# ScalarE's first q/k copy a unit later, the residual's x in unit 14 of the body ahead, and the sums of squares in two halves

## The chip, the cores and the metric

One Trainium2 chip, and one of its cores: TensorE (PE), VectorE (DVE), ScalarE (ACT), GpSimd (POOL) and SyncE (SP) with its DMA queue. The metric is the device time of one execution in microseconds (us), median of the runs. A change of 0.5%, some 2.9 us here, is about what a measurement of this kernel can tell from no change.

## The reference

A sandwich of two residual steps over x of 8 batches of 512 tokens and 128 channels, float32. The first step is attention with 16 heads of 8 channels, followed inside by a small MLP; the second is a mixture of 8 experts of which each token takes two.

```python
x = x + layernorm(attn(layernorm(x)))
x = x + layernorm(moe(layernorm(x)))

def attn(x):                                    # x: [8, 512, 128]
    xn = rms_norm(x, ln1_w)
    q, k, v = (xn @ W for W in (Wq, Wk, Wv))    # 16 heads of 8
    q, k = (t * rsqrt(sum(t*t, -1) + 1e-6) for t in (q, k))
    s = (einsum('bqhd,bkhd->bhqk', q, k) + rel_bias[bucket]) * scale
    p = softmax(where(causal, s, -1e6))
    y = einsum('bhqk,bkhd->bqhd', p, v) @ Wo + x
    return relu(rms_norm(y, ln2_w) @ W1) @ W2 + y

def moe(x):                                     # 4096 tokens
    top_w, top_idx = top_k(softmax(x @ router_w.T), 2)
    h = silu(x @ gate_w[e].T) * (x @ up_w[e].T)           # 352 wide
    return sum of top_w * (h @ down_w[e].T) over the two experts of a token
```

## The kernel before

The work runs in bodies. Bodies 0 to 7 each do the attention of one batch in 20 units (unit = 5 × group of four heads + u). A unit is a block of scores on PE (`scores`), one `Exp` of 128x1024 on ScalarE (`exp_unit`), the multiplication by the table of position factors on VectorE or GpSimd (`mul`), and the product with v on PE (`pv01`, `pv23`, `pv4`). `scores(n)` waits for the exponential of unit n-2, since there are two score buffers. `pv23` of a group is issued in unit 1 of the group that follows and waits for VectorE's product of the group's unit 2; `pv4` is issued in unit 2 and waits for that of unit 4.

Beside these units, each body does two more things. It *prepares* a batch that comes later: `xar` normalises x, `pre_xt` transposes it, `pre_qk` projects q and k in two halves of two tiles each, and ScalarE copies each half out of the one buffer M0 and squares it (`pre_copy` with k = 1 and 2: one `Copy` into QK and one `Square` into SQ, 128x512 each). VectorE then sums the squares over the 8 channels of a head (`norm_sums`), ScalarE makes first guesses of the inverse roots (`root_seeds`), and VectorE finishes and applies them. And it *finishes* the batch before: output projection (`wo`, where VectorE adds XA, the residual's x, which ScalarE's `xa` makes in four instructions of 128x128), MLP, layer norm (`ln`, `xstat`, `xb` on VectorE) and routing. Bodies 8 and 9 run the experts' tiles, 40 of them early, beside what is left of the attention's finish.

Each engine runs its own list in order. Where a step stands in a list is written out by hand: the dictionaries `PE_AT`, `ACT_AT`, `DVE_AT` and `POOL_AT` (lines 43 to 50) give the unit of each step. A negative unit is counted back from the end of the body, so -4 is unit 16, -3 is 17, -2 is 18. Steps of the preparation at negative units stand in bodies 0 to 5 (for batches 2 to 7). Within a unit the list of the code's loop decides. On ScalarE the order in a unit is: copies of expert weights (from unit 15 of body 6), the exponential, `root_seeds`, `pre_copy` of v, `xar`, `pre_copy` of xt, qk0 and qk1, `xa`, `out_bank`, and the rest. On VectorE it is: the unit's multiplication, `norm_sums`, `norm_roots`, `norm_apply`, routing, the post-processing `post`, and at the end `ln`, `xstat` and `xb`. `ln` and `xstat` stand in unit 16 (`xstat` in 17 of body 7), `xb` in 19. In the odd bodies from 3 on (`takes`), VectorE also does the multiplication of units 6, 11 and 16 that GpSimd does elsewhere, as GpSimd scatters rows there.

`m0_free` counts the uses of M0, six per batch; its count 6b+2 is reached by the `Square` of the first q/k half and 6b+3 by that of the second. `pre_qk` of the second half on PE waits for the first of these, as both halves use the same buffer.

Of the kernel before, what the change touches and what calls it, by code (L numbers as in the profile page):

```python
# [41 lines left out]

PE_AT = (dict(val=1, turn0=4, turn1=8, xt=-5, qk0=-4, qk1=-2, rx=3, logits=4, vsum=1, o0=3, o1=3, yt=5, wo=6, zt=7, h0=8, h1=9, h2=10, h3=10, ffn_a=12, ffn=13, count=6, peel00=5, peel01=6, peel10=9, peel11=10),
    dict(rx=0, logits=1, vsum=0, count=3, o0=1, o1=2, yt=3, wo=5, zt=6, h0=7, h1=7, h2=7, h3=7, ffn_a=8, ffn=8))
ACT_AT = (dict(val=2, seed=1, xt=-6, qk0=-5, qk1=-2, out0=12, out1=1, rx=2, rexp=6, yt=4, ysq=12, zt=7, h0=8, h1=9, h2=10, h3=10, xb2=3, part0=4, half0=4, last0=6, part1=8, half1=9, last1=10, xar=-7, xa=1),
    dict(out1=0, rx=0, xb2=2, rexp=3, yt=4, zt=6, ysq=6, h0=6, h1=6, h2=7, h3=7, xa=3))
DVE_AT = (dict(norm0=-3, norm1=1, norm2=1, lg=2, top2=3, top2b=3, vsum=0, o0=1, o1=1, wo=4, ffn=13, astat=13, place=5, place2=6, tab0=6, tab1=6, tab2=9, ln=16, xstat=16, xb=19),
    dict(lg=1, top2=1, top2b=2, vsum=0, place=3, place2=3, tab0=4, tab1=17, tab2=21, o0=1, o1=2, wo=5, ffn=8, astat=9, ln=12, xstat=13, xb=15))
POOL_AT = (dict(far=9, yroot=11, aroot=14, xroot=19, sc0=5, sc1=10, sc2=13, sc3=17, sc4=22, sc5=22, sc6=23, sc7=23),
    dict(yroot=6, aroot=9, xroot=13, sc0=3, sc1=4, sc2=4, sc3=5, sc4=5, sc5=6, sc6=7, sc7=8))  # L50
# [21 lines left out]
def block_kernel(nc, x_d, ln1_d, wq_d, wk_d, wv_d, rel_d, scale_d, wo_d, ln2_d, w1_d, w2_d,  # L72
                 router_d, gate_d, up_d, down_d, out_d):
    NB, S, D = x_d.shape
    BUCKETS, H = rel_d.shape
    DH = D // H
    HID = w1_d.shape[1]
    E, I, _ = gate_d.shape
    T = S // P
# [23 lines left out]
    with ExitStack() as ctx:  # L103
# [19 lines left out]
        SQ = arena[:, WALL0 + 5632:WALL0 + 6656].rearrange("p (t c) -> p t c", t=T)  # L123
# [26 lines left out]
        SS = sb("SS", [P, T * 2 * H])  # L150
# [111 lines left out]
        m0_full, m0_free = sem("m0_full"), sem("m0_free")  # L262
# [4 lines left out]
        ss_rdy = sem("ss_rdy")  # L267
# [59 lines left out]
        USES0 = 6  # L327
# [670 lines left out]
        def _(act):  # L998
# [125 lines left out]
            PRE = ACT_AT[0]  # L1124
# [23 lines left out]
            for b in range(NB + 2):  # L1148
                at = ACT_AT[b >= NB]
                for n in positions(b):  # L1150
                    for i in lots_at(*divmod(NU * b + n - 1, NU)):
                        act.wait_ge(wt_full, i + 1)
                        if i == NHI:
                            act.wait_ge(pv_done, 3 * GROUPS * (NB - 1))
                            for m in range(2):
                                act.wait_ge(parts_out[m], 16 * NB)
                        copy_lot(act.copy, i)
                    if b < NB:
                        exp_unit(b, n)
                    if b == NB and n == 0:  # L1160
                        evac_x(0, 0)
                        step(0, 0)
                    if b == 0 and n in TABLE_AT:
                        exp_table(TABS // 2 + TABLE_AT.index(n))
                    if 1 <= due(PRE["seed"], b, n) < NB:
                        root_seeds(due(PRE["seed"], b, n))
                    if 1 <= due(PRE["val"], b, n) < NB:
                        pre_copy(due(PRE["val"], b, n), 3)
                    for m in range(2):
                        if 1 <= due(PRE[f"part{m}"], b, n) < NB:  # L1170
                            first_part(due(PRE[f"part{m}"], b, n), m)
                        if 1 <= due(PRE[f"half{m}"], b, n) < NB:
                            second_part(due(PRE[f"half{m}"], b, n), m)
                        if 1 <= due(PRE[f"last{m}"], b, n) < NB:
                            third_part(due(PRE[f"last{m}"], b, n), m)
                    if 2 <= due(PRE["xar"], b, n) < NB:
                        xar(due(PRE["xar"], b, n))
                    for k, name in enumerate(("xt", "qk0", "qk1")):
                        if 2 <= due(PRE[name], b, n) < NB:
                            pre_copy(due(PRE[name], b, n), k)  # L1180
                    if 1 <= b <= NB:
                        c = b - 1
                        if n == at["xa"]:
                            xa(c)
                    if b < NB and n == at["out0"]:
                        out_bank(b, 0)
                    if n == at["out1"] and 1 <= b <= NB:
                        out_bank(b - 1, 1)
                    if n == at["ysq"] and 1 <= b <= NB:
                        act.wait_ge(*drained(b, "wo"))  # L1190
                        if b >= 2:
                            act.wait_ge(yroot_rdy, b - 1)
                        for t in range(T):
                            ins = act.activation(A[:, t, :], Y[:, t, :], ACT.Square, accum_out=SSY[:, t:t + 1])
                        ins.then_inc(ssy_rdy, 1)
                    for k in uses(b):
                        if k in at and n == at[k]:
                            evac(b, k)
                    if b >= 2 and n == at["xb2"]:

                        act.wait_ge(xb_rdy, b - 1)
                        x2 = XB[b % 2]
                        act.activation(x2[:, :, 1, 0:D], x2[:, :, 0, 0:D], ACT.Copy).then_inc(xb2_rdy, 1)
                    if b % 2 and b >= 3 and n == at["rexp"]:
                        act.wait_ge(route_d, (b - 1) // 2)
                        act.activation(EX[:, :, :], EX[:, :, :], ACT.Exp).then_inc(route_e, 1)
                    for s in early_tile(b, n):
                        if s > 0:
                            step(s, s % RING)
# [39 lines left out]
        def _(dve):  # L1249
            steps = [0]  # L1250

            def link(ins):

                steps[0] += 1
                ins.then_inc(dve_step, 1)
                dve.wait_ge(dve_step, steps[0])
# [59 lines left out]
            link(dve.tensor_tensor_scan(CMR[:, 1:P], BR[:, P + 1:2 * P], BR[:, P + 1:2 * P], NEG, ALU.max, ALU.max))  # L1316
            dve.tensor_scalar(CMR, CMR, -1.0, None, ALU.mult).then_inc(bias_rows, 1)

            def norm_sums(b):

                dve.wait_ge(m0_free, USES0 * b + 3)
                link(dve.tensor_reduce(SS[:, :].rearrange("p (g h) -> p g h", h=H),  # L1322
                                       SQ[:, :, :].rearrange("p t c -> p (t c)").rearrange("p (g d h) -> p g h d", d=DH, h=H), AX, ALU.add))
                dve.tensor_scalar(SS[:, :], SS[:, :], KQ_EPS, None, ALU.add).then_inc(ss_rdy, 1)

            def norm_roots(b):

# [184 lines left out]
            x_moments(T, HX)  # L1512
            dve.wait_ge(x_in[1], 16)
            x_moments(HX, 2 * HX)
            norm_sums(0)
            norm_roots(0)
            norm_apply(0)
            for i in range(2, 4):
# [13 lines left out]
            dve.tensor_copy(TB[:, :], EROW[:, :])  # L1532
            ones_at_first(0)
            PRE = DVE_AT[0]
            if PRE["norm0"] < 0:
                norm_sums(1)
            for b in range(NB + 2):
                at = DVE_AT[b >= NB]
                for n in positions(b):
# [326 lines left out]
```

## Time and profile before

| what | value |
|---|---|
| median of 3 runs | 583.17 us (580.82 to 583.9) |
| the profiled execution | 581.4 us, of which 579.6 us is the span from its first to its last instruction |
| bodies 0 to 7 (attention) | about 42 to 368 us of the span |
| expert tiles | about 368 to 547 us |
| mean granted TensorE clock | 0.984 |

Times in the rows below are us from the span's start. A group's busy time is the sum of its instructions' durations; durations of neighbours overlap somewhat, as the next one starts before the last one's end is written. "idle" is the time for which an engine did nothing ahead of an instruction, with what ended it.

### The profile page before, as it was taken

What the parts mean: (1) busy time and instruction counts of PE and PEld (TensorE: products, weight loads), DVE (VectorE), ACT (ScalarE), POOL (GpSimd) and SP (SyncE); (2) the same over time, 40 slices, a digit from 0 to 9 for tenths busy, and PEclk for the clock granted to TensorE, in tenths of its full rate; (3) what the DMA queues carried; (4) which work ended last, traced back from release to release, by engine and by line L of the source; (5) the groups of instructions that cost most, each with busy time, mean ns of one, the idle gap of its engine ahead of it and who ended that gap; (6) DMA issues with size and microseconds to landing.
All of it is one profiled execution on the core that took longest, in us unless ns stands there. A gap on an engine that the chain in (4) does not pass through costs nothing.

```text
span 579.6 us, 14582 instructions
## 1 busy us (share of the span) xinstructions
PE 524.4 (90%) x4947; PEld 384.7 (66%) x4947; DVE 378.2 (65%) x1087; ACT 396.7 (68%) x884; POOL 353.9 (61%) x453
## 2 busy tenths in 40 slices
PE   6989899999899889898789899999999999999970
PEld 5655455556466456465456566697899999999830
DVE  6824584883985765998864886763766565555247
ACT  3488998888978788977788968564454555555325
POOL 6103635626529886437896636668858888876434
PEclk9999999999999999999999999999989999999985
DMA  7336323223214313213454630221212223321175
GB/s 198 81 124 173 110 83 101 70 79 102 75 45 133 100 61 112 80 39 124 112 160 131 152 95 25 71 56 57 61 52 70 66 75 87 91 79 38 34 290 145
DMA packets 47016, 55.62 MB, mean 96 GB/s; under 512 B 7376, under 2 KB 41056, under 8 KB 44784
## 3 DMA queue, kind: packets, MB, share of 16 engines
q1 hardware_dynamic: 42624, 45.76, 27.6%
q0 software_dynamic: 4320, 8.92, 4.7%
q8 instruction: 42, 0.69, 0.5%
q14 instruction: 30, 0.25, 0.1%
HBM read 36.27 MB, written 18.92 MB: 95 GB/s over the span
## 4 chain that ended last, share of the span: by engine, by line
PE 64%; DVE 16%; ACT 8%; issue 4%; DMA 3%; POOL 3%; DVEq 1%; SPq 0%; ACTq 0%; POOLq 0%
PE SC L862 15%; PE OA L739 9%; PE OA L872 7%; PE M L777 5%; PE M L813 4%; ACT arena L1006 3%; PE SC L721 3%; PE SC L725 2%; PE M L634 2%; DVE SS L1322 2%; PE SC L731 2%; PE M L653 1%; PE M L843 1%; PE M L853 1%; PE M L705 1%
## 5 line engine op out<-in xcount | busy, mean ns | idle before, releaser
L1006 ACT ACTIVATE arena<-SC 128x1024 f32<-128x1024 f32 x160 | 161.8, 1038 | 14.2 <-PE SC L726 11.9
L862 PE MATMUL SC<-arena 128*128 128x128 f32 (+1 forms) x852 | 107.2, 276 | 0.0
L862 PEld LDWEIGHTS SC<-arena 128*128 128x128 f32 (+1 forms) x852 | 99.7, 184 | 0.4 <-issue 0.3
L1752 POOL DMA_INDIRECT slots<-XBA,IDX x64 | 74.3, 1161 | 37.0 <-DVE IDX L1447 19.6
L739 PE MATMUL OA<-arena 128*32 128x256 f32 (+1 forms) x1536 | 88.9, 349 | 7.1 <-DVE arena L446 3.3
L1495 DVE TENSOR_TENSOR arena<-arena,SC 128x256 f32<-128x256 f32 (+1 forms) x142 | 43.7, 348 | 45.9 <-PE SC L862 39.7
L739 PEld LDWEIGHTS OA<-arena 128*32 128x32 f32 x1536 | 39.2, 109 | 44.5 <-issue 22.9
L445 POOL TENSOR_TENSOR arena<-arena 128x512 f32<-128x512 f32 x32 | 42.7, 1334 | 36.2 <-ACT arena L1006 35.9
L872 PE MATMUL OA<-arena 128*128 (+1 forms) x426 | 60.1, 277 | 3.3 <-DVE arena L1495 2.7
L438 POOL TENSOR_TENSOR arena<-arena 128x512 f32<-128x512 f32 x23 | 31.2, 1356 | 48.9 <-ACT arena L1006 48.9
L872 PEld LDWEIGHTS OA<-arena 128*128 128x128 f32 (+1 forms) x426 | 53.5, 192 | 4.6 <-issue 4.6
L1763 POOL DMA_INDIRECT ytok<-YSA,XGA x39 | 38.8, 994 | 26.1 <-ACT YSA L1109 18.5
L1355 DVE TENSOR_TENSOR arena<-arena 128x1024 f32<-128x1024 f32 x32 | 41.1, 1283 | 17.1 <-ACT arena L1006 17.1
L1503 DVE COPY arena<-arena 128x704 f32 x71 | 39.4, 555 | 16.7 <-issue 12.5
L1103 ACT ACTIVATE arena<-SC 128x256 f32<-128x256 f32 (+1 forms) x142 | 38.6, 324 | 15.9 <-PE SC L862 15.4
L438 DVE TENSOR_TENSOR arena<-arena 128x512 f32<-128x512 f32 x41 | 34.0, 832 | 18.9 <-ACT arena L1006 18.7
L725 PE MATMUL SC<-arena 72*128 72x384 bf16 x128 | 35.2, 329 | 6.5 <-ACT arena L1006 6.5
L721 PE MATMUL SC<-arena 72*128 72x512 bf16 x128 | 38.3, 380 | 2.3 <-ACT arena L1006 1.3
L1763 POOL DMA_INDIRECT ytok<-arena x32 | 33.2, 1039 | 11.7 <-POOL IDLE L1757 7.9
L445 DVE TENSOR_TENSOR arena<-arena 128x512 f32<-128x512 f32 x32 | 26.1, 816 | 18.3 <-ACT arena L1006 18.2
L1109 ACT ACTIVATE YSA<-OA,XGA 128x128 f32<-128x128 f32 x39 | 14.3, 367 | 31.5 <-PE OA L872 30.6
L1757 POOL MEMSET IDLE<- 128x128 f32 x103 | 27.1, 263 | 10.9 <-DVE IDX L1447 10.7
(254 smaller groups left out, 1073.9 us busy)
## 6 DMA issues: line engine op xcount, KB each, us to landing
arena<-parts SPq DMA_DIRECT2D x90, 192.0 KB
parts<-arena SPq DMA_DIRECT2D x16, 384.0 KB, 2.7
arena<-ytok SPq DMA_DIRECT2D x8, 512.0 KB, 6.7
XGA<-slots SPq DMA_DIRECT2D x39, 65.0 KB, 1.9
arena<-slots SPq DMA_DIRECT2D x32, 65.0 KB, 1.9
X<-in_L_attn_x SPq DMA_DIRECT2D x4, 512.0 KB, 5.2
out<-X SPq DMA_DIRECT2D x8, 256.0 KB, 2.4
arena<-parts SPq DMA_DIRECT2D x12, 96.0 KB
```

The lines of the kernel that those rows point to most:

```text
L438: return eng.tensor_tensor(v, v, tab, ALU.mult)
L445: return [eng.tensor_tensor(a, a, TAB[:, h0:h0 + 3:2, P:3 * P], ALU.mult), eng.tensor_tensor(z, z, TAB[:, h0:h0 + 3:2, P:2 * P], ALU.mult)]
L721: mm = pe.matmul(s[:, 512 * i:512 * i + 512], KS[0:ROWS, h, 0:P], QS[0:ROWS, h, :], start=True, stop=True)
L725: pe.matmul(s[:, 512 * i:512 * i + 384], KS[0:ROWS, h, P:2 * P], QS[0:ROWS, h, P:4 * P], start=True, stop=True)
L739: mm = pe.matmul(OA[32 * j:32 * j + 32, q0:q0 + n], vals[:, t, 32 * h:32 * h + 32], probs(j), start=first, stop=last, skip_group_check=True)
L862: mm = pe.matmul(SC[0:n, r % 2, 512 * m + P * c:512 * m + P * (c + 1)], WSEL[s % 4][:, I * m + i0:I * m + i0 + n], XGT[r % 2], start=True, ...
L872: mm = pe.matmul(OA[:, 0:P], HTB[r % 2][0:n, P * c:P * (c + 1)], WALL[0:n, bass.ds(off + 2 * I + P * c, P)], start=c == 0, stop=c == NIC - 1)
L1006: act.activation(EB[u], SC[:, n % 2, :], ACT.Exp).then_inc(exp_done, 1)
L1355: dve.tensor_tensor(e, e, TAB[:, heads, P:3 * P], ALU.mult).then_inc(mul_dve, 1)
L1495: ins = dve.tensor_tensor(HTB[r % 2][0:k, c0:c1], SGB[r % 2][0:k, c0:c1], SC[0:k, r % 2, 512 + c0:512 + c1], ALU.mult)
L1752: pool.indirect_dma_start(out=slots_d.ap(), out_offset=bass.IndirectOffsetOnAxis(ap=IDX[b // 2 % 2][:, k, T * r + t:T * r + t + 1], axis=0 ...
L1763: pool.indirect_dma_start(out=ytok_d.ap(), out_offset=bass.IndirectOffsetOnAxis(ap=XG[r][:, D + 1:D + 2].bitcast(I32), axis=0), in_=YS[r], ...
```

## The change

Three entries of ScalarE's list move, and one step of VectorE's is split:

- qk0 (copy and square of the first q/k half) goes from unit 15 to unit 16, behind that unit's exponential instead of ahead of it. PE's projection stays in unit 16 of PE's list.
- `xa(c)` goes from unit 1 of body c+1 (unit 3 of body 8 for the last batch) to unit 14 of body c itself, behind the copy of xt in that unit.
- `norm_sums` reduces two tiles at a time. The first half stands in unit 16 of VectorE's list and waits for the first half's square, the second in unit 17, where the whole one stood; the addition of the small constant stays with the second.

```diff
-ACT_AT = (dict(val=2, seed=1, xt=-6, qk0=-5, qk1=-2, ..., xar=-7, xa=1),
-    dict(out1=0, rx=0, ..., xa=3))
-DVE_AT = (dict(norm0=-3, norm1=1, norm2=1, ...
+ACT_AT = (dict(val=2, seed=1, xt=-6, qk0=-4, qk1=-2, ..., xar=-7, xa=14),
+    dict(out1=0, rx=0, ...))
+DVE_AT = (dict(sums0=-4, sums1=-3, norm1=1, norm2=1, ...
...
-                    if 1 <= b <= NB:
-                        c = b - 1
-                        if n == at["xa"]:
-                            xa(c)
+                    for c in (b - 1, b):
+                        if 0 <= c < NB and NU * b + n == NU * c + PRE["xa"]:
+                            xa(c)
...
-            def norm_sums(b):
-                dve.wait_ge(m0_free, USES0 * b + 3)
-                link(dve.tensor_reduce(SS[:, :]..., SQ[:, :, :]..., AX, ALU.add))
-                dve.tensor_scalar(SS[:, :], SS[:, :], KQ_EPS, None, ALU.add).then_inc(ss_rdy, 1)
+            def norm_sums(b, i):
+                dve.wait_ge(m0_free, USES0 * b + 2 + i)
+                half = slice(2 * T * H // 2 * i, 2 * T * H // 2 * (i + 1))
+                link(dve.tensor_reduce(SS[:, half]..., SQ[:, 2 * i:2 * i + 2, :]..., AX, ALU.add))
+                if i == 1:
+                    dve.tensor_scalar(SS[:, :], SS[:, :], KQ_EPS, None, ALU.add).then_inc(ss_rdy, 1)
...
-                    if 1 <= due(PRE["norm0"], b, n) < NB:
-                        norm_sums(due(PRE["norm0"], b, n))
+                    for i in range(2):
+                        if 1 <= due(PRE[f"sums{i}"], b, n) < NB:
+                            norm_sums(due(PRE[f"sums{i}"], b, n), i)
```

## Rows read from the trace of the kernel before

**Rows 1.** The page: engines' busy time, and the chain that ended last.

```profile
PE 524.4 (90%) x4947; PEld 384.7 (66%) x4947; DVE 378.2 (65%) x1087; ACT 396.7 (68%) x884; POOL 353.9 (61%) x453
PE 64%; DVE 16%; ACT 8%; issue 4%; DMA 3%; POOL 3%; DVEq 1%; SPq 0%; ACTq 0%; POOLq 0%
```

**Rows 2.** Waits of ScalarE: who for whom, us in total, times, longest.

```profile
ACT arena L1018 <- PE M L653: 8.8, 10, 1.2
```

**Rows 3.** Timeline of ScalarE, body 1 into 2: start, us, what, [idle before].

```profile
105.54 1.02 ACT L1006 ACTIVATE arena<-SC 128x1024 f32<-128x1024 f32 x1
107.45 0.60 ACT L1018 ACTIVATE arena<-M 128x512 f32<-128x512 f32 x1 [0.90 <-PE M L653]
107.95 0.59 ACT L1019 ACTIVATE arena<-M 128x512 f32<-128x512 f32 x1
108.42 2.87 ACT L1006 ACTIVATE arena<-SC 128x1024 f32<-128x1024 f32 x3
...
115.45 1.63 ACT L1052 ACTIVATE XA<-X,NM,RSR 128x128 f32<-128x128 f32 x4
117.43 0.60 ACT L1086 ACTIVATE OS<-OA 128x512 f32<-128x512 f32 x1 [0.34 <-PE OA L739]
```

**Rows 4.** Timeline of PE, body 1 into 2.

```profile
109.51 0.34 PE L725 MATMUL SC<-arena 72*128 72x384 bf16 x1 [1.09 <-ACT arena L1006]
...
113.24 0.60 PE L721 MATMUL SC<-arena 72*128 72x512 bf16 x2 [0.22 <-ACT arena L1006]
113.78 1.08 PE L739 MATMUL OA<-arena 128*32 128x256 f32 x24
...
116.72 0.64 PE L739 MATMUL OA<-arena 128*32 128x256 f32 x8
```

**Rows 5.** Timeline of DVE, body 1 into 2; last, a smaller reduce in body 5.

```profile
107.28 1.11 DVE L1602 TENSOR_SCALAR A<-A,MVP,RZ 128x128 f32<-128x128 f32 x4
...
110.40 0.94 DVE L445 TENSOR_TENSOR arena<-arena 128x512 f32<-128x512 f32 x1
...
112.30 1.92 DVE L1322 TENSOR_REDUCE SS<-arena 128x128 f32<-128x1024 f32 x1 [0.62 <-ACT arena L1019]
...
114.39 1.22 DVE L1355 TENSOR_TENSOR arena<-arena 128x1024 f32<-128x1024 f32 x1
...
256.43 0.29 DVE L1443 TENSOR_REDUCE POSF<-PSEL 128x16 f32<-128x128 f32 x1
```

**Rows 6.** Timelines of DVE, PE and ScalarE, body 3 into 4.

```profile
191.75 0.69 DVE L438 TENSOR_TENSOR arena<-arena 128x512 f32<-128x512 f32 x1 [2.21 <-ACT arena L1006]
...
196.95 1.08 PE L739 MATMUL OA<-arena 128*32 128x256 f32 x24 [0.85 <-DVE arena L446]
...
200.33 0.64 PE L739 MATMUL OA<-arena 128*32 128x256 f32 x8 [0.36 <-DVE arena L1355]
...
199.28 0.31 ACT L1035 ACTIVATE RSQ<-SS 128x128 f32<-128x128 f32 x1 [2.00 <-DVE SS L1324]
...
201.37 0.58 ACT L1086 ACTIVATE OS<-OA 128x512 f32<-128x512 f32 x1
```

**Rows 7.** Timelines of DVE and PE, body 0 into 1.

```profile
71.73 0.95 DVE L445 TENSOR_TENSOR arena<-arena 128x512 f32<-128x512 f32 x1 [3.19 <-ACT arena L1006]
...
84.00 0.63 PE L634 MATMUL M<-IDN,YN 128*128 128x128 f32 x4 [0.39 <-DVE YN L1372]
```

**Rows 8.** Timelines of ScalarE, POOL and DVE, body 6 into 7.

```profile
316.02 0.65 ACT L429 COPY arena<-M 128x320 f32<-128x320 f32 x2 [0.56 <-PE M L843]
...
322.69 1.28 POOL L445 TENSOR_TENSOR arena<-arena 128x512 f32<-128x512 f32 x1 [2.26 <-ACT arena L1006]
...
327.41 2.06 DVE L1614 TENSOR_SCALAR XBA<-X,MVP,RZ 128x128 f32<-128x128 f32 x4 [0.90 <-POOL RZ L1736]
```

**Rows 9.** Timeline of ScalarE, body 7 and the experts' first tiles.

```profile
361.42 0.53 ACT L429 COPY arena<-M 128x256 f32<-128x256 f32 x2 [0.45 <-PE M L843]
...
382.20 1.64 ACT L1052 ACTIVATE XA<-X,NM,RSR 128x128 f32<-128x128 f32 x4
```

More of the change, by code:

```diff
@@ L44 @@
     dict(rx=0, logits=1, vsum=0, count=3, o0=1, o1=2, yt=3, wo=5, zt=6, h0=7, h1=7, h2=7, h3=7, ffn_a=8, ffn=8))
-ACT_AT = (dict(val=2, seed=1, xt=-6, qk0=-5, qk1=-2, out0=12, out1=1, rx=2, rexp=6, yt=4, ysq=12, zt=7, h0=8, h1=9, h2=10, h3=10, xb2=3, part0=4, half0=4, last0=6, part1=8, half1=9, last1=10, xar=-7, xa=1),
-    dict(out1=0, rx=0, xb2=2, rexp=3, yt=4, zt=6, ysq=6, h0=6, h1=6, h2=7, h3=7, xa=3))
-DVE_AT = (dict(norm0=-3, norm1=1, norm2=1, lg=2, top2=3, top2b=3, vsum=0, o0=1, o1=1, wo=4, ffn=13, astat=13, place=5, place2=6, tab0=6, tab1=6, tab2=9, ln=16, xstat=16, xb=19),
+ACT_AT = (dict(val=2, seed=1, xt=-6, qk0=-4, qk1=-2, out0=12, out1=1, rx=2, rexp=6, yt=4, ysq=12, zt=7, h0=8, h1=9, h2=10, h3=10, xb2=3, part0=4, half0=4, last0=6, part1=8, half1=9, last1=10, xar=-7, xa=14),
+    dict(out1=0, rx=0, xb2=2, rexp=3, yt=4, zt=6, ysq=6, h0=6, h1=6, h2=7, h3=7))
+DVE_AT = (dict(sums0=-4, sums1=-3, norm1=1, norm2=1, lg=2, top2=3, top2b=3, vsum=0, o0=1, o1=1, wo=4, ffn=13, astat=13, place=5, place2=6, tab0=6, tab1=6, tab2=9, ln=16, xstat=16, xb=19),
     dict(lg=1, top2=1, top2b=2, vsum=0, place=3, place2=3, tab0=4, tab1=17, tab2=21, o0=1, o1=2, wo=5, ffn=8, astat=9, ln=12, xstat=13, xb=15))
@@ L1317, in _ @@
             dve.tensor_scalar(CMR, CMR, -1.0, None, ALU.mult).then_inc(bias_rows, 1)
-            def norm_sums(b):
-                dve.wait_ge(m0_free, USES0 * b + 3)
-                link(dve.tensor_reduce(SS[:, :].rearrange("p (g h) -> p g h", h=H),
-                                       SQ[:, :, :].rearrange("p t c -> p (t c)").rearrange("p (g d h) -> p g h d", d=DH, h=H), AX, ALU.add))
-                dve.tensor_scalar(SS[:, :], SS[:, :], KQ_EPS, None, ALU.add).then_inc(ss_rdy, 1)
+            def norm_sums(b, i):
+                dve.wait_ge(m0_free, USES0 * b + 2 + i)
+                half = slice(2 * T * H // 2 * i, 2 * T * H // 2 * (i + 1))
+                link(dve.tensor_reduce(SS[:, half].rearrange("p (g h) -> p g h", h=H),
+                                       SQ[:, 2 * i:2 * i + 2, :].rearrange("p t c -> p (t c)").rearrange("p (g d h) -> p g h d", d=DH, h=H), AX, ALU.add))
+                if i == 1:
+                    dve.tensor_scalar(SS[:, :], SS[:, :], KQ_EPS, None, ALU.add).then_inc(ss_rdy, 1)
             def norm_roots(b):
@@ L1514, in _ @@
             x_moments(HX, 2 * HX)
-            norm_sums(0)
+            norm_sums(0, 0)
+            norm_sums(0, 1)
             norm_roots(0)
@@ L1534, in _ @@
             PRE = DVE_AT[0]
-            if PRE["norm0"] < 0:
-                norm_sums(1)
+            for i in range(2):
+                if PRE[f"sums{i}"] < 0:
+                    norm_sums(1, i)
             for b in range(NB + 2):
@@ L1553, in _ @@
                         step(0, 0)
-                    if 1 <= due(PRE["norm0"], b, n) < NB:
-                        norm_sums(due(PRE["norm0"], b, n))
+                    for i in range(2):
+                        if 1 <= due(PRE[f"sums{i}"], b, n) < NB:
+                            norm_sums(due(PRE[f"sums{i}"], b, n), i)
                     if 1 <= due(PRE["norm1"], b, n) < NB:
```

## The prediction

> **What bounds the kernel now.** I read the page first. PE is busy for 90% of the span and holds 64% of the chain that ended last, VectorE 16% and ScalarE 8% [rows 1]. So PE sets the pace, and the other engines count only where PE or ScalarE waits for them. The table of waits then names what the change aims at: ScalarE stood ten times, 8.8 us in all, ahead of the q/k copy for PE's projection [rows 2]. Six of these are first halves in bodies 0 to 5, 0.9 us each. Last I read the timelines around each end of a body, where the moved steps stand, engine beside engine; the reader is to lay rows 3, 4 and 5 over each other. In body 1, ScalarE ends the exponential of unit 15 at 106.56, waits 0.90, makes copy and square until 108.54, and only then takes up the exponentials of units 16 to 18 [rows 3]. PE waits 1.09 us for that of unit 16 and later 0.22 for that of unit 19 [rows 4]. VectorE uses the same time for `ln` and `xstat` from 107.28 on, and waits 0.62 for the second square [rows 5]. Bodies 2 and 4 repeat this within 0.05 us.
>
> **Part 1, ScalarE in bodies 0 to 5.** Two edits meet here. Moving qk0 takes away the wait of 0.90. But `xa` now stands in unit 14, right ahead of unit 15's exponential. Four instructions in a row take 1.63 us, 1.54 to the start of the next [rows 3]. In body 1 unit 15's exponential therefore starts at 105.54 + 1.54 = 107.08. Exponentials follow each other at (2.87 - 1.02)/2 = 0.93, so unit 16's starts at 108.01 and the first copy at 108.94. Copy and square take 107.45 to 108.54 = 1.09, so the square ends at 110.03. It ended at 108.54, and this is 1.5 us later. The wait itself is gone, since PE's projection is long done. Unit 16's exponential ends at 109.03 instead of 109.44, and PE's wait of 1.09 shrinks by 0.4, but PE's second projection waits for the first square, which frees M0, and so starts no earlier than before. By the end of the body ScalarE is 1.54 - 0.90 = 0.64 behind, up to 0.1 of it hidden.
>
> Where `xa` stood, it cost almost nothing. After it ScalarE waits another 0.34 for `pv4` ahead of `out_bank` [rows 3], so that taking 1.54 away there makes a longer wait and no gain. Of the gain in body 1 nothing is left, and 0.4 to 0.6 of loss stand for PE.
>
> **Part 2, VectorE in bodies 1, 2 and 4.** VectorE's list is strictly in order, and the first half of the sums stands in unit 16 ahead of `ln` and `xstat`. Body 3 shows this: its multiplication of unit 16 waited 2.21 [rows 6], and `ln` only started behind it. Now the first half waits for a square that ends at 110.03, while `ln` could have run from 107.28. Behind it stand `ln`, `xstat`, the multiplication of unit 17, for which `pv23` waits, and all the rest of VectorE's list.
>
> The cost of half a reduce is not in the trace. It lies between a reduce of 128 elements, 0.29, and the whole one of 1024, 1.92 [rows 5]; in a straight line 0.29 + 384 x (1.92 - 0.29)/896 = 0.99. The bounds are half of 1.92 = 0.96 and the whole 1.92; I take 0.99. The VectorE page of the Trainium skill ("VectorE: DVE Perf Modes", The perf-mode tier table) has a reduce at one element per cycle, with a fixed term of some 150 cycles (The TRN2 errata section), 0.69 us for half as an estimate. Here the whole reduce took 1.92 and not the 1.22 that this would make, so the trace disagrees and decides; by the page the total below would be 0.9 us smaller.
>
> Then: first half 110.06 to 111.05; `ln` and `xstat` take what they took, 107.28 to 110.40 = 3.12, to 114.17; unit 17's two products take 0.94 and about 0.4 beside GpSimd, 0.3 less without it (a product of 512 columns takes 0.69 in rows 6), so they end at 115.2 to 115.5. Before, they ended at about 111.7, well ahead of `pv23` at 113.78 [rows 4]. Now `pv23` starts at 115.25, 1.4 us late (1.4 to 1.7). The other side: if I am wrong on the order and only VectorE's own work counts, the lateness is ScalarE's 0.5. Behind `pv23`, PE's list (v's projection, scores of unit 2, `pv4`) is contiguous; `pv4` moves from 116.72 to 118.1. Unit 19's product, for which `pv4` waits, moves from 114.39 to about 116.4 and ends at 117.6, in time. `out_bank`, the next exponentials and all that PE does follow with 1.4. Three such bodies: 4.2 (2.7 to 4.8, the lower end if `xb`, which took 2.06 beside GpSimd [rows 8], gets cheaper and body 4 into 5 goes by VectorE alone).
>
> **Part 3, bodies 3 and 5.** VectorE's multiplication of unit 16 waited for the exponential anyway and starts 0.4 earlier now, then the first half waits 0.4 for its square, and ends at about 193.3. `pv23` starts 0.6 to 0.9 later than 196.95. But the second half is short: the sum is ready at about 199.1 instead of 199.3, ScalarE's wait of 2.00 [rows 6] stays about as long, and `out_bank`, which had `xa` ahead of it until 201.37, now waits for `pv4` only. `pv4` ended at 201.0 and ends at about 201.4 now. So `out_bank` comes out where it was: 0 (-0.5 to +0.5), twice.
>
> **Part 4, body 0.** No `ln` there; VectorE was idle for 3.19 [rows 7], so the first half is free and the chain from the sums to YN, for which PE waited 0.39, starts 0.45 earlier. Against it ScalarE's delay is 0.4. I take 0 (-0.2 to +0.4).
>
> **Part 5, `xa` in bodies 6 and 7.** There is no preparation any more, but expert weights are copied from unit 15 on, PE transposes into M0 and ScalarE copies out, each waiting for the other. In body 6 ScalarE waits 0.56 for the first lot [rows 8], in body 7 0.45 [rows 9]. `xa` ahead of it takes 1.54 and hides behind just that: 1.54 - 0.56 = 1.0 and 1.54 - 0.45 = 1.1 later, less 0.1 for end overlap. Body 6 goes on through GpSimd's product of unit 18 (322.69) to `xb` at 327.41 [rows 8], of which VectorE's part isn't late, so 0.6 (0 to 1.0). Body 7 ends with the last exponential, for which the experts' first tile waits: 0.9 (0 to 1.1). The 1.64 us taken out of the tiles' time at 382.20 [rows 9] lay beside PE, which had no gap there: nothing.
>
> **Sum.** 4.2 + 0 + 0 + 0.6 + 0.9 = 5.7 us later. The profiled execution, 579.6 of span and 581.4 in all, goes to 587.1. Against the median of 583.17, which lies 1.8 above it, this is 588.9. Adding all lower bounds gives 2.7 - 1.0 - 0.2 = +1.5 and 584.7; all upper ones 4.8 + 1.0 + 0.4 + 1.0 + 1.1 = +8.3 and 591.5.
>
> **The rivals.** *The removed waits pay (faster, 0.10).* The waits of 0.9 go six times, 5.4 us, and the sums come half a reduce earlier; 577.8. For it speaks that ScalarE's exponentials stand in PE's way there (1.09 and 0.22). It needs a VectorE that loses nothing in unit 16, so its place is the first half's start against `ln`'s: it decides if the square ended before about 108.5, 1.5 us earlier than I have it. `xa` ahead of it speaks against. This is what the Trainium skill ("Trace Analysis", Optimizing Scalar/DVE Operations) recommends, to break up an instruction of an unsaturated engine that makes bubbles elsewhere. [...]
>
> *The delays are hidden (same, 0.18).* VectorE's lateness counts in `pv23` alone, and PE catches up later in a body, as where it now waits 0.9 us for other work of VectorE [rows 6]. Half of 4.2 and none of part 5 would be left: 585.3 at most, 583.5 likely.
>
> *It goes on down VectorE's list (slower still, 0.14).* `xstat` ends 3.7 later, GpSimd's root and `xb` follow, and routing in bodies 3 and 5, which runs on VectorE, is pushed into the next products: another 1 us in each of three bodies, 592.
>
> My forecast has 0.58. With it and the last rival, slower by over 0.5% has 0.72; within 0.5% 0.18; faster 0.10. The range, 583.5 to 592, leaves out the faster rival and some of the two ends.
>
> **What would show it.** Right: the wait of L1018 for PE gone in six places; a new wait of 1 to 1.5 us of VectorE for the square ahead of the first half in bodies 1, 2 and 4, with `ln` behind it; PE waiting 0.8 to 1.5 ahead of `pv23` for the product of unit 17; ScalarE's wait for `pv4` ahead of `out_bank` grown to about 2; the first copy of weights 1 us later in bodies 6 and 7. Wrong: `ln` starting before the first half; `pv23` on time; bodies 1, 2 and 4 no longer than before. Parts 3 and 4 are the weakest: each is a difference of two delays of nearly the same size.

## The result, and the profile after

| | kernel before | changed kernel |
|---|---|---|
| median of the runs side by side | 581.69 us (579.74 to 584.09, 10 runs) | 603.19 us (601.36 to 607.58, 10 runs) |
| ratio, 95% interval | 1 | 1.0376 [1.0345, 1.0407] |
| span of the profiled execution | 579.6 us | 602.2 us |
| mean granted clock | 0.984 | 0.967 |

The change costs 21.5 us. The forecast had 5.7 and the range ended at 592.0: the direction was right, and the size was too small by a factor of almost four. One run further down (of Q alone, 591.09 us at a granted clock of 0.973) lay in a slower state and is left out of the numbers there. The page of the changed kernel, busy time and the chain that ended last (to lay beside [rows 1]):

```profile
PE 534.4 (89%) x4947; PEld 388.8 (65%) x4947; DVE 395.4 (66%) x1095; ACT 396.7 (66%) x884; POOL 353.6 (59%) x453
PE 57%; DVE 17%; ACT 9%; POOL 5%; issue 5%; DMA 4%; DVEq 1%; SPq 0%; ACTq 0%; POOLq 0%
```

PE issues the same 4947 products and is busy 10 us longer; VectorE has eight instructions more and is busy 17 us longer. So the same instructions take more time; how much of that is in the loss is read further down. The table of waits of the changed kernel (who for whom, us in total, times, longest):

```profile
DVE arena L438 <- ACT arena L1006: 24.3, 17, 3.7
ACT RSQ L1035 <- DVE SS L1325: 17.4, 6, 3.5
ACT OS L1086 <- PE OA L739: 17.0, 8, 3.2
PE OA L739 <- DVE arena L446: 13.2, 6, 2.3
DVE SS L1322 <- ACT arena L1019: 6.7, 8, 1.2
```

The wait of L1018 for PE [rows 2] no longer stands among the long ones, as the diff means it to. In its place stand others. VectorE waits longer for exponentials (first line; before: 18.7 us) and for the square ahead of the first half (last line; before, the whole reduce waited 4.5 us, 6 times, for the second square), PE for unit 17's product ahead of `pv23` (five of the six waits, 2.3 us each; before: 3.3 us, 3 times, two of them there), and ScalarE for the sums and for `pv4`. Where they lie shows in body 1 into 2, the stretch of [rows 3 to 5]. VectorE first:

```profile
109.68 1.19 DVE L1356 TENSOR_TENSOR arena<-arena 128x1024 f32<-128x1024 f32 x1
112.90 0.69 DVE L438 TENSOR_TENSOR arena<-arena 128x512 f32<-128x512 f32 x1 [2.03 <-ACT arena L1006]
114.78 1.03 DVE L1322 TENSOR_REDUCE SS<-arena 128x64 f32<-128x512 f32 x1 [1.19 <-ACT arena L1019]
115.85 2.16 DVE L1606 TENSOR_SCALAR A<-A,MVP,RZ 128x128 f32<-128x128 f32 x4
118.04 1.12 DVE L1611 TENSOR_TENSOR X<-X,A 128x512 f32<-128x512 f32 x1
...
120.97 0.42 DVE L446 TENSOR_TENSOR arena<-arena 128x256 f32<-128x256 f32 x1
121.31 1.01 DVE L1322 TENSOR_REDUCE SS<-arena 128x64 f32<-128x512 f32 x1
122.35 1.23 DVE L1325 TENSOR_SCALAR SS<-SS 128x128 f32<-128x128 f32 x1
```

ScalarE's timeline in the same place, to lay beside [rows 3]:

```profile
110.32 1.64 ACT L1052 ACTIVATE XA<-X,NM,RSR 128x128 f32<-128x128 f32 x4
111.86 1.92 ACT L1006 ACTIVATE arena<-SC 128x1024 f32<-128x1024 f32 x2
113.66 0.59 ACT L1018 ACTIVATE arena<-M 128x512 f32<-128x512 f32 x1
114.14 0.60 ACT L1019 ACTIVATE arena<-M 128x512 f32<-128x512 f32 x1
...
126.61 0.60 ACT L1086 ACTIVATE OS<-OA 128x512 f32<-128x512 f32 x1 [2.35 <-PE OA L739]
```

Then PE's timeline of the same kernel, and under it a view by stretches (busy time of PE, weight loads, VectorE, ScalarE and GpSimd with their instructions; then the granted clock, as a share of full speed, the DMA share and GB/s):

```profile
118.52 0.60 PE L721 MATMUL SC<-arena 72*128 72x512 bf16 x2 [0.61 <-ACT arena L1006]
121.44 1.14 PE L739 MATMUL OA<-arena 128*32 128x256 f32 x24 [2.32 <-DVE arena L446]
122.52 2.08 PE L659 MATMUL M<-WQKV,arena 128*128 128x128 f32 x8
124.52 0.58 PE L795 MATMUL M<-WQKV,XSUM 128*1 128x128 f32 x2
```

```profile
118.00:121.40 3.40, 0.60 (x2) 0.11 (x2) 3.30 (x13) 2.29 (x3) 1.36 (x3) 1.00 0.46 159
122.60:126.00 3.40, 3.40 (x18) 2.27 (x22) 3.40 (x7) 0.62 (x2) 0.89 (x1) 0.54 0.36 118
```

Read from the top. ScalarE takes the copy without a wait now, but the exponentials of units 15 and 16 start behind `xa`. VectorE has nothing to do for 2.03 us ahead of unit 15's product, because it needs the first of them; then for 1.19 ahead of the first half. `ln` then takes 2.16 instead of 1.11 and the addition to X 1.12 instead of 0.69, because they now run while GpSimd makes products. PE has two products in 3.4 us, stands still for 2.32 ahead of `pv23`, and behind that its granted clock is 0.54, about the lower level of 1.2 GHz: v's projection takes 2.08. In the kernel before, the eight products of that line took 1.16 at full clock. By the granted clock in stretches of half a microsecond, the kernel before has no fall in attention at all; here eight lie between 64 and 310.

How far each end of a body is later can be read from the first product of the dense network's second layer (L777, unit 12 of each body) in PE's timeline: it starts in body 1 at 98.17 before and 102.95 after, in body 7 at 354.48 and 377.08. The differences of neighbours:

| end of body | 0 | 1 | 2 | 3 | 4 | 5 | 6 |
|---|---|---|---|---|---|---|---|
| forecast, us | 0 | 1.4 | 1.4 | 0 | 1.4 | 0 | 0.6 |
| measured, us | 4.8 | 4.4 | 4.1 | 2.8 | 4.1 | 1.8 | 0.6 |

The sum is 22.6, all of the difference between the spans. Body 7 adds 1.8 at body 8's product, and the experts' part gives that back.

The list of instructions by line (name, operation, count, then busy us in total and mean ns of one, then the idle time ahead) shows on the whole kernel where VectorE's extra 17 us lie; before, and then the same lines after:

```profile
L1614 DVE TENSOR_SCALAR XBA<-X,MVP,RZ 128x128 f32<-128x128 f32 x32 | 12.7, 468 | 1.4 <-POOL RZ L1736 1.4
L1602 DVE TENSOR_SCALAR A<-A,MVP,RZ 128x128 f32<-128x128 f32 x32 | 9.9, 383 | 0.9 <-POOL RZ L1736 0.9
L1607 DVE TENSOR_TENSOR X<-X,A 128x512 f32<-128x512 f32 x8 | 5.5, 689 | 0.2
L1324 DVE TENSOR_SCALAR SS<-SS 128x128 f32<-128x128 f32 x8 | 2.3, 293 | 0.3
L446 DVE TENSOR_TENSOR arena<-arena 128x256 f32<-128x256 f32 x32 | 19.4, 607 | 0.0
```

```profile
L1606 DVE TENSOR_SCALAR A<-A,MVP,RZ 128x128 f32<-128x128 f32 x32 | 14.3, 517 | 0.2
L1611 DVE TENSOR_TENSOR X<-X,A 128x512 f32<-128x512 f32 x8 | 10.4, 1296 | 0.2
L1618 DVE TENSOR_SCALAR XBA<-X,MVP,RZ 128x128 f32<-128x128 f32 x32 | 9.8, 377 | 1.2 <-POOL RZ L1740 1.2
L1325 DVE TENSOR_SCALAR SS<-SS 128x128 f32<-128x128 f32 x8 | 7.1, 890 | 0.3
L446 DVE TENSOR_TENSOR arena<-arena 128x256 f32<-128x256 f32 x32 | 30.7, 958 | 0.0
```

`ln` costs 4.4 us more, the addition to X 4.9, the small addition behind the sums 4.8, and xb 2.9 less: work that met no GpSimd product before now meets one, and the other way round. The reduces themselves, in halves, cost 16.3 together against 15.2. The largest row (last line, 11.3 us more) is not part of the loss. Nearly all of it is two products, at 230.41 and 322.82:

```profile
230.41 5.73 DVE L446 TENSOR_TENSOR arena<-arena 128x256 f32<-128x256 f32 x1
```

Most others of this form take about 0.4; this one lasts as long as GpSimd makes one product behind the other, from 230.66 to 235.85, and the one at 322.82 takes 5.75 in the same way. PE shows no wait behind either.

### The profile page after: what moved, and what is told of

Read it like the earlier page. It is cut to its first block, busy times and chain, and to the rows that moved or that the text cites. A ratio compares the mean times of both kernels' runs of the same rounds, so it can differ in the third digit from the quotient of the medians.

```text
span 602.2 us, 14598 instructions
## 1 busy us (share of the span) xinstructions
PE 534.4 (89%) x4947; PEld 388.8 (65%) x4947; DVE 395.4 (66%) x1095; ACT 396.7 (66%) x884; POOL 353.6 (59%) x453
## 4 chain that ended last, share of the span: by engine, by line
PE 57%; DVE 17%; ACT 9%; POOL 5%; issue 5%; DMA 4%; DVEq 1%; SPq 0%; ACTq 0%; POOLq 0%
PE SC L862 12%; PE OA L739 9%; PE OA L872 6%; PE M L777 4%; PE M L813 4%; ACT arena L1006 3%; PE SC L725 3%; PE SC L721 3%; DVE A L1606 2%; PE M L659 2%; ACT XA L1052 2%; PE M L634 2%; DVE X L1611 1%; PE SC L731 1%; DVE SS L1322 1%
## 5 line engine op out<-in xcount | busy, mean ns | idle before, releaser
L739 PE MATMUL OA<-arena 128*32 128x256 f32 (+1 forms) x1536 | 91.8, 359 | 15.9 <-DVE arena L446 13.2
L1756 POOL DMA_INDIRECT slots<-XBA,IDX x64 | 71.5, 1117 | 34.5 <-DVE IDX L1448 17.2
L739 PEld LDWEIGHTS OA<-arena 128*32 128x32 f32 x1536 | 40.2, 111 | 55.0 <-issue 22.7
L445 POOL TENSOR_TENSOR arena<-arena 128x512 f32<-128x512 f32 x32 | 41.4, 1293 | 53.4 <-ACT arena L1006 53.2
L438 POOL TENSOR_TENSOR arena<-arena 128x512 f32<-128x512 f32 x23 | 29.9, 1298 | 48.2 <-ACT arena L1006 48.2
L438 DVE TENSOR_TENSOR arena<-arena 128x512 f32<-128x512 f32 x41 | 30.8, 754 | 24.5 <-ACT arena L1006 24.3
L725 PE MATMUL SC<-arena 72*128 72x384 bf16 x128 | 37.0, 342 | 4.3 <-ACT arena L1006 4.3
L445 DVE TENSOR_TENSOR arena<-arena 128x512 f32<-128x512 f32 x32 | 23.4, 733 | 14.6 <-ACT arena L1006 14.4
```

Source lines behind the costliest of these rows:

```text
L438: return eng.tensor_tensor(v, v, tab, ALU.mult)
L445: return [eng.tensor_tensor(a, a, TAB[:, h0:h0 + 3:2, P:3 * P], ALU.mult), eng.tensor_tensor(z, z, TAB[:, h0:h0 + 3:2, P:2 * P], ALU.mult)]
L725: pe.matmul(s[:, 512 * i:512 * i + 384], KS[0:ROWS, h, P:2 * P], QS[0:ROWS, h, P:4 * P], start=True, stop=True)
L739: mm = pe.matmul(OA[32 * j:32 * j + 32, q0:q0 + n], vals[:, t, 32 * h:32 * h + 32], probs(j), start=first, stop=last, skip_group_check=True)
L1756: pool.indirect_dma_start(out=slots_d.ap(), out_offset=bass.IndirectOffsetOnAxis(ap=IDX[b // 2 % 2][:, k, T * r + t:T * r + t + 1], axis=0 ...
```

## The experiments

Three edits can be set apart: q/k's first half in unit 16 (Q), `xa` in unit 14 (X), the first half of the sums in unit 16 (S). Where S is undone, both halves stand in unit 17. The eighth setting, none of the three, is the kernel before but for its sums, which are one reduce there (the split by itself was not run); the ratios are to the kernel before on the same chip.

| | ratio | interval |
|---|---|---|
| Q | 1.0048 | [1.0011, 1.0084] |
| X | 1.0224 | [1.0188, 1.0261] |
| S | 1.0294 | [1.0269, 1.0318] |
| Q and X | 1.0160 | [1.0110, 1.0210] |
| Q and S | 1.0254 | [1.0181, 1.0328] |
| X and S | 1.0372 | [1.0321, 1.0423] |
| all three | 1.0376 | [1.0345, 1.0407] |

**S undone (Q and X).**

```diff
-DVE_AT = (dict(sums0=-4, sums1=-3, ...
+DVE_AT = (dict(sums0=-3, sums1=-3, ...
```

> Edit to the changed kernel: both halves of the sums stand in unit 17, behind ln and xstat; the rest of the change stays. Theory 1 (the first half blocks VectorE's list; ln and xstat are pushed beside GpSimd's product of unit 18; pv23 waits 2.3 us and the clock falls behind that wait): VectorE starts ln without a wait, pv23 waits under 1 us, most of the falls of the clock in the attention bodies are gone, 584 to 589 us. Rival (ScalarE: xa in unit 14 holds the exponentials up, and the sums' place matters little): 598 us or more.

Measured 591.43 us against 581.23, between the two expectations. The place of the first half is worth more than half of the loss, but 1.6% stay. Unit 15's product still waits 2 us for the exponential behind `xa`, in every body.

**X undone (Q and S).** `xa` is back in unit 1 of the next body (in body 8, unit 3).

```diff
-... xar=-7, xa=14),
+... xar=-7, xa=21),
-                        if 0 <= c < NB and NU * b + n == NU * c + PRE["xa"]:
+                        if 0 <= c < NB and NU * b + n == NU * c + PRE["xa"] + 2 * (c == NB - 1):
```

> Edit to the changed kernel: xa goes back to unit 1 of the next body (unit 3 of body 8). Theory 1: the first half of the sums still stands ahead of ln and now waits for a square that ends 1.5 us earlier; ln still runs beside GpSimd's product; pv23 waits 1 to 2 us in bodies 1, 2 and 4, 588 to 597 us. Rival (ScalarE's xa in unit 14 is the cause): 583 us or less.

Measured 595.37 against 581.23. The end of body 0 is back where it was (-0.1 us against 4.8), so that this loss is `xa`'s. The ends of bodies 1 to 5 keep 1.1 to 2.9 us. PE still waits 2.3 to 3.1 us, five times, for unit 17's product (14.6 us with one wait of 1.5 elsewhere).

**Q undone (X and S).**

```diff
-ACT_AT = (... qk0=-4, ...
+ACT_AT = (... qk0=-5, ...
```

> Edit to the changed kernel: ScalarE's first q/k copy goes back to unit 15; xa in unit 14 and the two halves stay. Theory 1: the square ends 0.9 us earlier, so the block in VectorE's list is shorter by that; 592 to 600 us. Rival (xa in unit 14 is the cause, the sums' place matters little): 600 us or more, as PE's wait for the exponentials grows again.

Measured 603.85 against 581.23, the same as with all three, and the time that was expected of the rival; but the rival's reason is hardly what the trace shows: PE's waits for exponentials are 9.6 us in all against 8.0, and those for VectorE stay (13.0 against 13.2). The square does come earlier and the first half waits only 0.27 for it. Then `ln` starts earlier too:

```profile
110.91 3.10 DVE L1606 TENSOR_SCALAR A<-A,MVP,RZ 128x128 f32<-128x128 f32 x4
```

It now lies under GpSimd's products of units 16 and 18 (110.81 and 112.64) and takes 3.10 instead of 2.16, so that unit 17's product ends at 117.39, no earlier than in the changed kernel once the end of body 0 (0.8 here, 4.8 there) is taken off: 116.6 in both. Where `xa` or the first half is there alone, moving the copy gives less loss by the ratios (1.0224 to 1.0160, 1.0294 to 1.0254), with intervals that overlap; where both are, it gives nothing.

**PE's wait filled.** The changed kernel, with five idle products of PE (ten instructions into the bank that is taken next) in front of `pv23` in bodies 1 to 6; this adds work of no use and takes none away.

```diff
+                            if n == 1 and 1 <= b <= 6:
+                                take1(b, "vsum")
+                                keep_busy(5, bank1(b, "vsum"))
                             pv23(*before)
```

> Edit to the changed kernel: in unit 1 of bodies 1 to 6, PE does five idle products of 128x256 into a bank that is written anew by the next step, ahead of pv23, where it waits for VectorE. No result changes. Theory 1 with the clock as its second cost: the falls of the clock at the ends of bodies 1 to 5 vanish, each worth 1.7 us, 592 to 597 us. Rival (the falls are not tied to these waits, or cost nothing): 602 us or more, as the products add work.

Measured 599.74 against 581.23, ratio 1.0319 [1.0263, 1.0375], between the two expectations. PE's timeline in the same place, and the stretch behind it:

```profile
117.47 2.32 PE L640 MATMUL M<-IDN 128*128 128x256 f32 x10
119.96 1.08 PE L739 MATMUL OA<-arena 128*32 128x256 f32 x24 [0.16 <-DVE arena L446]
120.97 1.16 PE L659 MATMUL M<-WQKV,arena 128*128 128x128 f32 x8
```

```profile
120.00:123.40 3.40, 3.09 (x42) 2.03 (x46) 3.37 (x4) 0.62 (x2) 2.01 (x2) 1.00 0.49 118
```

The product is waited for as long as before, but v's projection now runs at full clock, 1.16 instead of 2.08. One fall is left in attention (at 281, behind a wait of 1.58 for another product; the changed kernel has a wait of 1.53 there and no fall). The ends of bodies 1 and 2 cost 3.25 and 3.34 us here where they cost 4.40 and 4.14, so the lower clock is about a fifth to a quarter of the loss there, and the delay that VectorE brings the rest. The time of the whole run tells less: in unit 1 of body 1 the ten products stand where PE of the changed kernel doesn't wait, and take 2.3 us themselves (75.15 to 77.41). The Trainium skill ("Perfetto Trace Analysis", Matmul Optimizations) asks for matmuls back to back, since the engine scales its power with its use; the trace agrees, in the direction.

**Q alone.**

```diff
-... sums0=-4, sums1=-3, ... qk0=-4, ... xa=14
+... sums0=-3, sums1=-3, ... qk0=-4, ... xa=21
```

> The kernel before with one part of the change: ScalarE's first q/k copy in unit 16; xa back in unit 1, both halves of the sums in unit 17. By the timelines of before the wait of 0.9 us goes in six bodies and nothing takes its place, as VectorE's list isn't blocked: 577 to 580 us. If ScalarE's wait was hidden anyway: 583 us.

Measured 584.75 (580.76 to 586.32, 7 runs) against 580.18. In the profile the ends of bodies 0 to 5 move by -0.3 to +0.9 us, so the wait of 0.9 us that the edit removes gains nothing. GpSimd's product of unit 16 starts earlier with its exponential, at 107.26 instead of 109.53, and lies over `ln`, which takes 2.14 instead of 1.11; PE now waits 0.27 ahead of `pv23` and 0.58 ahead of `pv4`. One low-clock stretch at 338 to 345, in a body the edit does not touch, costs 3.0.

**X alone and S alone.** The diffs, to the changed kernel, are those above, combined (X: `sums0=-3`, `qk0=-5`; S: `qk0=-5`, `xa=21`).

> The kernel before with one part of the change: xa in unit 14 of the body ahead; the first q/k copy in unit 15, both halves of the sums in unit 17. By the timelines of before: ScalarE is 1.54 us late in six bodies and 1 us in two more, of which PE feels part: 586 to 592 us. If xa there is harmless: 583 us.

> The kernel before with one part of the change: the first half of the sums in unit 16, the second in 17; the first q/k copy in unit 15 and xa in unit 1. Theory 1: the square ends at 108.5 where ln could start at 107.3, so the block is 1.3 us and half a reduce in bodies 1, 2 and 4, and ln runs into GpSimd's product: 585 to 592 us. If the split pays as such: 578 to 581 us.

X alone: 592.73, just above what was expected. S alone: 596.73, more than expected, and it shows best how `ln` gets longer. VectorE and GpSimd in body 1 into 2 of that kernel:

```profile
108.89 1.01 DVE L1322 TENSOR_REDUCE SS<-arena 128x64 f32<-128x512 f32 x1 [1.29 <-ACT arena L1019]
109.94 3.12 DVE L1606 TENSOR_SCALAR A<-A,MVP,RZ 128x128 f32<-128x128 f32 x4
113.09 1.12 DVE L1611 TENSOR_TENSOR X<-X,A 128x512 f32<-128x512 f32 x1
```

```profile
109.86 1.27 POOL L438 TENSOR_TENSOR arena<-arena 128x512 f32<-128x512 f32 x1 [2.29 <-ACT arena L1006]
111.69 1.28 POOL L445 TENSOR_TENSOR arena<-arena 128x512 f32<-128x512 f32 x1 [0.56 <-ACT arena L1006]
```

The same four instructions of `ln` that took 1.11 us from 107.28 on [rows 5], when GpSimd was idle, take 3.12 when GpSimd's products of units 16 and 18 lie over them: 2.01 more, of the 2.55 that the two products last. In X alone `ln` starts at 111.63, ends ahead of GpSimd's product at 112.94, and takes 1.11 again. The Trainium skill ("SBUF — State Buffer", Who interferes with whom) has VectorE and GpSimd share one pair of ports; where a VectorE instruction runs in a mode that takes both of its ports, whoever issues first holds the pair for the whole instruction. The trace agrees, with these 2.01 us and with the half reduces, which the page counts among the ones that don't contend on this chip: one took 1.01 in S alone, at 108.89, with GpSimd idle up to 109.86, and 1.00 in the last run below, at 114.12, with GpSimd products beside it from 113.24 on.

**`ln` and `xstat` behind unit 17's product.** If what stands ahead of unit 17's product is the cost, it should help to move `ln` and `xstat` out of its way; tried on the changed kernel, on S alone, and on X alone.

```diff
-... ln=16, xstat=16, xb=19
+... ln=17, xstat=17, xb=19
-                        if n == at["xstat"] + (b == NB - 1):
+                        if n == at["xstat"]:
```

> The changed kernel, with `ln` and `xstat` one unit later in VectorE's list: they now stand behind the product of unit 17 instead of ahead of it. ScalarE's order is that of the change. Theory: what the change costs is what stands ahead of unit 17's product (first half, `ln`, `xstat`), and PE's wait of 2.3 us for it with the half clock behind. Then 588 to 595, the waits of L739 for DVE L446 fall from 13.2 us to under 5, and at most three falls of the clock are left. Rival 1, ScalarE's delay by `xa` alone sets the time: 599 or more, with PE waiting for ScalarE instead. Rival 2, the lateness goes on down VectorE's list in any case, through `xb`: 597 or more, with longer waits of L819 for XBA.

> The sums in two halves alone (first half in unit 16, q/k and xa as before), with `ln` and `xstat` behind unit 17's product. Theory as in the run beside it: nearly all of the 15 us of the halves alone go, 581 to 587. Rival, the first half itself or a second dependent instruction is the cost: 592 or more.

> Only xa in unit 14 (q/k and the sums as before, both halves in unit 17), with `ln` and `xstat` behind unit 17's product. If xa's 12 us come through VectorE's list (the product of unit 15 waits for the late exponential and pushes `ln` and `xstat` into GpSimd's products), 583 to 588. If they come from the exponentials that start 1.5 us later, for which PE waits itself: 591 to 595.

Measured 612.39, 608.01 and 615.73 against 581.66 (ratios 1.0560, 1.0476 and 1.0591): each is slower still than the kernel that it was tried on, by 9 to 23 us. Waits of the first of these kernels:

```profile
PE M L819 <- DVE XBA L1618: 12.9, 6, 2.2
DVE XBA L1618 <- POOL RZ L1740: 7.1, 6, 1.2
PE OA L739 <- DVE arena L446: 1.6, 1, 1.6
```

PE's wait ahead of `pv23` for unit 17's product is gone, as the theory had it (13.2 to 1.6 us, and the 1.6 is for another product), and the theory's time was wrong by 17 us and more. The wait now stands at x's transposes: behind `xstat` come GpSimd's root, `xb`, and PE, which waits 2.2 us for it, again with the lower clock behind. The rival named with the first of these runs, that the lateness goes on down VectorE's list through `xb`, is what happened. So VectorE's list at a body's end has two deadlines, unit 17's product and `xb`, and no room between them: in the kernel before it runs from 104.90 to 121 with 0.49 and 0.62 idle, though its busy share over the span is only 65%.

**`ln` one unit earlier in the kernel before.** To beat both: `ln` placed into the 2.21 us that VectorE waits in bodies 3, 5 and 7 [rows 6].

```diff
-... ln=16, xstat=16, ...
+... ln=15, xstat=16, ...
```

> The kernel before, with `ln` alone one unit earlier (15 instead of 16): in bodies 3, 5 and 7 it then runs in the 2.2 us in which VectorE waits for the exponential of unit 16, and unit 17's product comes about 0.9 us earlier; in the other bodies VectorE's order is the same. If PE's wait ahead of `pv23` there (3.3 us in three places) sets the time: 578.5 to 580.5 against 581.5. Rival, PE waits for something else right behind: no change.

Measured 584.43 (580.86 to 587.51, 11 runs) against 581.66, ratio 1.0041 [1.0008, 1.0075]: no gain. PE's two waits for unit 17's product fell from 0.85 to 0.30 us each and the body ends moved by 0.3 us in the same two places, too little to be measured.

**`ln` and `xstat` ahead of the first half.** The changed kernel; the first half stays in unit 16, ahead of unit 17's product.

```diff
-... ln=16, xstat=16, ...
+... ln=15, xstat=15, ...
```

> The changed kernel, with `ln` and `xstat` in unit 15 of VectorE's list: ahead of the first half of the sums, which stays in unit 16, ahead of unit 17's product. Theory: from unit 15's product to xb VectorE has no slack, so that every idle us in that stretch comes out at x's transposes or at `pv23`. Here `ln` and `xstat` fill the 1.2 us in which VectorE waits for the square, and xb's root starts a half reduce earlier; the 2.0 us ahead of unit 15's product stay. Then 592 to 599, with L739's waits for L446 still at 1 us or more each, as unit 17's product is no earlier than half a microsecond to one. Rival, the place of the first half doesn't matter, xa's delay and the clock do: 601 or more.

Measured 592.98 against 580.98, ratio 1.0212 [1.0147, 1.0277]; the changed kernel had 1.0376. VectorE's timeline in this kernel:

```profile
109.49 0.69 DVE L438 TENSOR_TENSOR arena<-arena 128x512 f32<-128x512 f32 x1 [2.02 <-ACT arena L1006]
110.09 2.06 DVE L1606 TENSOR_SCALAR A<-A,MVP,RZ 128x128 f32<-128x128 f32 x4
...
114.12 1.00 DVE L1322 TENSOR_REDUCE SS<-arena 128x64 f32<-128x512 f32 x1
115.16 0.69 DVE L445 TENSOR_TENSOR arena<-arena 128x512 f32<-128x512 f32 x1
```

No idle time is left in this stretch but that ahead of unit 15's product. PE waits 0.53 ahead of `pv23` instead of 2.32 (expected: 1 us or more) and keeps its clock there, and the ends of bodies 1, 2 and 4 cost 1.5 us each. The same instructions in another order are worth about 9 us.

## Why the prediction was right or wrong, point by point

**The direction and the chain of Part 2 held.** The first half stands ahead of `ln` in VectorE's list and waits for a late square (1.19 us, forecast 1 to 1.5), `ln` and `xstat` stand behind it, and PE waits ahead of `pv23`. With the 4.78 us of body 0's end taken off, the first half starts at 110.00 and `ln` at 111.07, forecast 110.06 and 111.05. The wait came out as forecast partly by luck: by Part 2's own times (107.28 to 110.06) it is 2.8, and it is 1.19 only because unit 15's product is late, which the prediction does not follow. Half a reduce cost 1.03, forecast 0.99. ScalarE's wait for `pv4` ahead of `out_bank` is 2.35 in body 1, forecast about 2.

**The size of Part 2 failed: 1.4 us an end of a body, measured 4.4, 4.1 and 4.1; PE's wait ahead of `pv23` 2.3, forecast 0.8 to 1.5.** Two things are behind it. "`ln` and `xstat` take what they took, 3.12" was wrong: from 115.85 to the product of unit 17 at 120.40 they took 4.55, 1.4 more, since a step that starts later also starts beside other work of GpSimd. S alone, where `ln` took 3.12 by itself, shows this without `xa`. Against that, xb got cheaper, as the lower bound had it (2.07 to 1.10), but it lies behind `pv23`. Second, PE's wait of 2.3 us came with the lower clock, which the sum left out. In body 1 the two add up: `pv23` starts 2.9 us late and not 1.4 (by the prediction's own times 1.47), and from its start to that of `pv4` PE takes 4.46 (121.44 to 125.90) instead of 2.94, which makes 4.4. Without the lower clock part of that 1.5 would be spent waiting for VectorE: with the wait filled the ends of bodies 1 and 2 are 1.15 and 0.8 shorter.

**Part 1 held on ScalarE and missed a step behind it.** With the 4.78 taken off, unit 15's exponential starts at 107.08 and the first square ends at 109.96, forecast 107.08 and 110.03. The loss that stands for PE was put at 0.4 to 0.6. But VectorE's product of unit 15 needs that very exponential and stands ahead of everything else in the list, `ln` too. It waited 0.49 before and waits 2.03 now. In the changed kernel this 1.54 makes nothing later, since the first half has to wait for its square anyway. Where the first half stands in unit 17, or behind `ln`, the 1.54 is lost to the list in full: X alone costs 2.2%, with 1.5 to 1.7 us at the ends of bodies 1 to 4, and the kernel with `ln` first, in which little but this wait is left, 2.1%.

**Part 3, forecast 0 twice, was 2.8 and 1.8.** The zero was a difference of two delays with VectorE's and GpSimd's durations held fixed. Up to `ln` it came out (193.32 with the 13.32 us of the ends before taken off, forecast 193.3). But at the end of body 3 `ln` took 2.17 instead of 1.11 and the addition 1.12 instead of 0.69, PE waited 2.33 ahead of `pv23`, and `out_bank` did not come out where it was.

**Part 4, forecast 0 in body 0, was 4.8, the largest of all.** There the order of the sums was indeed free (S alone: 0.3 us). What I had as "ScalarE's delay of 0.4" set off something else. GpSimd's and PE's timelines in the changed kernel:

```profile
84.02 1.27 POOL L445 TENSOR_TENSOR arena<-arena 128x512 f32<-128x512 f32 x1 [4.04 <-ACT arena L1006]
85.25 2.78 POOL L446 TENSOR_TENSOR arena<-arena 128x256 f32<-128x256 f32 x1
```

```profile
64.30 1.93 PE L739 MATMUL OA<-arena 128*32 128x256 f32 x16 [1.28 <-POOL arena L438]
88.18 1.94 PE L739 MATMUL OA<-arena 128*32 128x256 f32 x24 [1.50 <-POOL arena L446]
```

In the kernel before, GpSimd's second product of that unit took 0.72 and ended at 83.77, and VectorE's next products began at 83.78. Here GpSimd comes a moment later, meets them, and takes 2.78; PE waits 1.50 and falls to the lower clock. X alone shows the same with GpSimd only 0.3 us later (83.36 instead of 83.05, again 2.78): 0.3 us became 2.9. Of that the late product is about 1.0 (PE's product behind it starts 1.3 late, at 86.29) and the fall of the clock behind it 1.6. With X and S, where Q is undone, GpSimd's product takes 2.78 and PE waits 1.49 as well, but the clock stays, and the end costs only 0.8. The first of the two rows of PE is not explained either: a wait of 1.28, the same in the kernel before, was followed by the lower clock here and not there. PE's later products of L739 give the size of the two falls: it is 0.17 late at 64.30 and 1.70 at 68.31 (64.13 and 66.61 before), 3.19 late at 88.18 (84.99 before) and 4.78 at the end. So about 3.1 us of the 4.8 lie in two falls of the clock, for which the sum had no term, and 1.0 in the late product; in between, PE waits 0.61 instead of 0.22 for an exponential. The first fall begins ahead of `xa` (68.57) and of every other step that the change moves in body 0, so that nothing here shows it to be the change's.

**Part 5 held for body 6 and not for body 7.** The first copy of weights comes 0.9 us late in body 6 (338.89 - 316.02 = 22.9, of which 22.0 were there already) and 1.0 in body 7 (385.00 - 361.42 = 23.6 against 22.6). The end of body 6 costs 0.6, as forecast. Body 7's 0.9 did not reach the end of the kernel: 1.8 us stand at body 8's product, and the experts' part made them good.

**The rivals.** That the removed waits pay was wrong in kind: Q alone gains nothing, and S alone costs 2.9%. That the delays are hidden was wrong. The third, that it goes on down VectorE's list, came nearest, and it too was priced with the durations of the kernel before.

**What stays open.** The eight settings do not add up (0.5% + 2.2% + 2.9% against 3.8%), as one edit's idle time lies partly inside another's. How much of the whole loss is lower clock is not shown: the run with the filled wait is 0.6% (3.3 us) faster than the changed kernel by the ratios, but the intervals overlap, its products cost 2.3 us where there was no wait, and the fall at 64 is missing in it ahead of the first of them. What decides whether a wait of 1.3 to 1.6 us is followed by a fall is open too. No version was found that is faster than the kernel before.

## What to carry to other kernels

An engine that is 65% busy over the span can be full in the stretch that matters: lay its timeline over one whole period, and follow each new idle time at the head of that stretch down to the next deadline on every list behind it. Durations of VectorE and GpSimd in a trace hold only for the neighbours they had there; before a step is moved, look at what the other of the two does at the new time. Here 0.9 us less waiting gained nothing twice, as `ln` then lay under one more of GpSimd's products. Breaking up an instruction can only help if the first part's input is there when its turn comes in the list; here it took the wait for a late input to a place with more work behind it.

## What the runs showed of the hardware that was not expected

Four instructions of `ln` took 1.11, 2.06, 2.16 or 3.12 us, by how many GpSimd products lay over them, a GpSimd product of 256 columns 0.72 or 2.78, and one of VectorE's 0.41 or 5.73. Of PE, each of five waits of 2.3 us in otherwise dense work was followed, in the profile after, by a stretch at the lower clock, as in body 1 at a granted clock of 0.54, where eight products took 2.08 instead of 1.16; filling the wait with ten products that do nothing kept the clock at 1.00 there. A wait of 1.28 us, and one of 1.5, was followed by the lower clock in one kernel and not in another.
